# Query and output projections of the attention as plain fp32 products instead of three fp32r products of high and low parts

## The diff under test

The query projection multiplies `w_att[:, 0]` with a single fp32 tile `xnT`, and the output projection multiplies a single fp32 tile `oT` with `w_att[:, 3]`: four products each where there were twelve. ScalarE's copies out of PSUM stay and now write these fp32 tiles. The two VectorE subtractions of a turn (`tokens_low`, `output_low`) and the splitting of the two weights at the start of each layer (two ScalarE copies, two VectorE subtractions) are gone. Waits on `xnTl` and `oTl` become waits on `xnT` and `oT`. The order of all other work in the turn is as it was.

```diff
-            xnTh, xnTl = (ab(own(n), [P, 2, SEQ], F32R) for n in ("xnTh", "xnTl"))
+            xnT = ab(own("xnT"), [P, 2, SEQ])
...
-            oTh, oTl = (ab(own(n), [P, 2, SEQ], F32R) for n in ("oTh", "oTl"))
-            wh, wl = (ab(own(n), [P, 2, 2, D], F32R) for n in ("wh", "wl"))
+            oT = ab(own("oT"), [P, 2, SEQ])
...
-            q_parts = [(wh, xnTh), (wh, xnTl), (wl, xnTh)]
-            o_parts = [(oTh, wh), (oTl, wh), (oTh, wl)]
...
                 def project_q(i, r):
-                    wait(pe, q("xnTl"), i + 1)
+                    wait(pe, q("xnT"), i + 1)
...
                     for hf in range(HALF):
-                        for n, (w_, x_) in enumerate(q_parts):
-                            for k in range(2):
-                                mm = pe.matmul(pj[:, hf * SEQ:(hf + 1) * SEQ], w_[:, 0, k, hf * P:(hf + 1) * P],
-                                               x_[:, k, :], start=n == 0 and k == 0, stop=n == 2 and k == 1)
+                        for k in range(2):
+                            mm = pe.matmul(pj[:, hf * SEQ:(hf + 1) * SEQ], w_att[:, 0, k, hf * P:(hf + 1) * P],
+                                           xnT[:, k, :], start=k == 0, stop=k == 1)
...
                 def project(i):
-                    wait(pe, q("oTl"), i + 1)
+                    wait(pe, q("oT"), i + 1)
...
                     for t in range(TPB):
-                        for n, (o_, w_) in enumerate(o_parts):
-                            for k in range(2):
-                                mm = pe.matmul(pj[:, t * D:(t + 1) * D], o_[:, k, t * P:(t + 1) * P], w_[:, 1, k, :],
-                                               start=n == 0 and k == 0, stop=n == 2 and k == 1)
+                        for k in range(2):
+                            mm = pe.matmul(pj[:, t * D:(t + 1) * D], oT[:, k, t * P:(t + 1) * P], w_att[:, 3, k, :],
+                                           start=k == 0, stop=k == 1)
...
-                    act.activation(xnTh[:].rearrange("p k n -> p (k n)"), tp[:], ACT.Copy).then_inc(S(q("xnT")), 1)
+                    act.activation(xnT[:].rearrange("p k n -> p (k n)"), tp[:], ACT.Copy).then_inc(S(q("xnT")), 1)
...
-                    act.activation(oTh[:].rearrange("p k n -> p (k n)"), tp[:], ACT.Copy).then_inc(S(q("oT")), 1)
+                    act.activation(oT[:].rearrange("p k n -> p (k n)"), tp[:], ACT.Copy).then_inc(S(q("oT")), 1)
...
                 wait(act, q("w_in"), 64)
-                for n, w in enumerate((0, 3)):
-                    act.activation(wh[:, n], w_att[:, w], ACT.Copy).then_inc(S(q("wh")), 1)
...
-                def tokens_low(i):
-                    wait(dve, q("xnT"), i + 1)
-                    dve.tensor_tensor(xnTl[:].rearrange("p k n -> p (k n)"), tp[:],
-                                      xnTh[:].rearrange("p k n -> p (k n)").bitcast(F32), ALU.subtract
-                                      ).then_inc(S(q("xnTl")), 1)
-
-                def output_low(i):
-                    wait(dve, q("oT"), i + 1)
-                    dve.tensor_tensor(oTl[:].rearrange("p k n -> p (k n)"), tp[:],
-                                      oTh[:].rearrange("p k n -> p (k n)").bitcast(F32), ALU.subtract
-                                      ).then_inc(S(q("oTl")), 1)
...
-                    wait(dve, q("wh"), 2)
-                    for n, w in enumerate((0, 3)):
-                        dve.tensor_tensor(wl[:, n], w_att[:, w], wh[:, n].bitcast(F32), ALU.subtract)
```

More of the change, by code:

```diff
@@ L180, in wait @@
             eng.wait_ge(S(name), value)
-        PER_LAYER = dict(w_in=64, wh=2, cleared=3, ctx_in0=4 * BATCH, ctx_in1=4 * BATCH)
+        PER_LAYER = dict(w_in=64, cleared=3, ctx_in0=4 * BATCH, ctx_in1=4 * BATCH)
         PER_LAYER.update((n, 4 * BATCH) for n in ("s_mm", "mx"))
         PER_LAYER.update((n, 2 * BATCH) for n in ("bn", "mv", "sT_mm", "exp", "pv_mm", "oR"))
-        PER_LAYER.update((n, BATCH) for n in ("var", "rstd", "xn", "xnT_mm", "xnT", "xnTl", "k_mm", "kTh", "kTl", "kBh",
+        PER_LAYER.update((n, BATCH) for n in ("var", "rstd", "xn", "xnT_mm", "xnT", "k_mm", "kTh", "kTl", "kBh",
                                               "kPl", "v_mm", "vt", "q_mm", "qh", "ql", "mxT_mm", "mxT", "turn_mm",
-                                              "rsum", "on", "oT_mm", "oT", "oTl", "proj", "x_out"))
+                                              "rsum", "on", "oT_mm", "oT", "proj", "x_out"))
         block = ctx.enter_context(nc.Block())
@@ L420, in tokens_T @@
                     if not early(i, 1):
-                        wait(pe, q("xnTl"), i)
+                        wait(pe, q("xnT"), i)
                     if not early(i, 3):
-                        wait(pe, q("oTl"), i - 2)
+                        wait(pe, q("oT"), i - 2)
                     elif i == 2:
@@ L487, in maxima_T @@
                     wait(pe, q("mx"), 4 * i + 4)
-                    wait(pe, q("xnTl"), upto(i + 2))
+                    wait(pe, q("xnT"), upto(i + 2))
                     if last(i, BATCH):
-                        wait(pe, q("oTl"), i - 1)
+                        wait(pe, q("oT"), i - 1)
                     for t in range(TPB):
@@ L544, in output_T @@
                     if last(i, BATCH):
-                        wait(pe, q("oTl"), i)
+                        wait(pe, q("oT"), i)
                     for t in range(TPB):
@@ L924, in body @@
                     if router:
-                        if there(i - 1):
-                            output_low(i - 1)
                         if there(i + 3):
@@ L938, in body @@
                             largest(i + 1, 2)
-                        if there(i + 2):
-                            tokens_low(i + 2)
                         if there(i + 1):
```

## The computation

```python
def attention(x, ctx, g, wq, wk, wv, wo):       # x: 32 x 256 x 256, ctx: 32 x 77 x 256, fp32, 16 heads of 16
    n = layernorm(x)
    q, k, v = n @ wq.T, ctx @ wk.T, ctx @ wv.T  # layer 0 adds a bias to each
    p = softmax(q @ k.T / 4)                    # per head
    return x + tanh(g) * ((p @ v) @ wo.T)       # layer 0 adds a bias
```

## The kernel as it stood

| | |
|---|---|
| Median of 3 runs | 2020.43 us (2017.74 to 2025.32) |
| Profiled execution, its own time / its span | 2026.71 us / 2024.9 us |
| TensorE products busy | 1666.6 us (82%), 15607 instructions |
| VectorE busy | 1355.9 us (67%), 3435 instructions |
| ScalarE busy | 1067.3 us (53%), 1888 instructions |
| GpSimd busy | 902.2 us (45%) |
| Chain that ended last | PE 45%, POOL 20%, issue 16%, DVE 8%, ACT 7%, DMA 3% |
| Granted TensorE clock, whole span | 0.906 of full speed |

### Profiler output for the unedited kernel

How to read it: one execution, slowest core, us unless ns; L and a number is a source line. 1 busy time by engine, 2 the same in 40 slices (tenths; PEclk the granted TensorE clock), 3 DMA queues, 4 the chain that set the end, 5 groups by cost and what they waited for, 6 DMA issues and landing times.

```text
span 2024.9 us, 46979 instructions
## 1 busy us (share of the span) xinstructions
PE 1666.6 (82%) x15607; PEld 1379.7 (68%) x15608; DVE 1355.9 (67%) x3435; ACT 1067.3 (53%) x1888; POOL 902.2 (45%) x1136
## 2 busy tenths in 40 slices
PE   5999999996488869999488888888885777777776
PEld 4777777775488858888356666666664677676765
DVE  4677777774956535555467666676645888888886
ACT  2566665664132223333144444444445888888886
POOL 2344333431377780000344444444415666666663
PEclk7999999997699989999779999999996888888888
DMA  5222122220043335555211111111100000000000
GB/s 158 65 66 74 57 74 64 63 65 1 31 151 130 127 112 156 157 158 157 84 39 36 38 40 38 42 34 37 42 4 1 22 16 21 16 16 21 16 21 21
DMA packets 123136, 124.85 MB, mean 62 GB/s; under 512 B 12096, under 2 KB 112448, under 8 KB 123072
## 3 DMA queue, kind: packets, MB, share of 16 engines
q1 hardware_dynamic: 110784, 90.42, 14.8%
q0 software_dynamic: 12288, 33.57, 5.2%
HBM read 61.03 MB, written 62.91 MB: 61 GB/s over the span
## 4 chain that ended last, share of the span: by engine, by line
PE 45%; POOL 20%; issue 16%; DVE 8%; ACT 7%; DMA 3%; POOLq 1%; SPq 0%; DVEq 0%; ACTq 0%
PE psum L1467 7%; POOL slot_x L1203 6%; PE psum L515 5%; PE psum L524 5%; PE psum L560 4%; POOL cv L1819 4%; PE psum L451 4%; ACT prob L714 3%; PE psum L464 3%; PE psum L1482 3%; PE psum L537 3%; POOL yg L1023 2%; DMA yg<-slot_y,idx 2%; PE psum L482 2%; PE psum L1448 2%
## 5 line engine op out<-in xcount | busy, mean ns | idle before, releaser
L714 ACT ACTIVATE prob<-psum 77x2048 f32<-77x2048 f32 x128 | 240.0, 1875 | 132.0 <-PE psum L515 131.1
L863 DVE TENSOR_REDUCE mx<-psum 128x8 f32<-128x616 f32 x256 | 204.2, 798 | 116.2 <-PE psum L482 115.6
L1819 POOL TENSOR_TENSOR cv<-cv,left 128x512 f32<-128x512 f32 x128 | 163.1, 1274 | 150.6 <-DVE cv L1642 150.6
L976 POOL TENSOR_TENSOR rstd<-var,half_neg 128x2 f32<-128x2 f32 x64 | 45.5, 712 | 333.0 <-DVE var L809 333.0
L993 POOL TENSOR_TENSOR kBh<-kTh,cst 128x308 fp32r<-128x308 f32 x128 | 87.8, 705 | 155.7 <-ACT kTh L681 63.9
L482 PE MATMUL psum<-kBh,qh 64*128 64x308 f32 x512 | 108.4, 419 | 59.2 <-DVE mx L863 55.4
L1736 ACT ACTIVATE cv<-psum,cb,cw 128x256 f32<-128x256 f32 x256 | 155.3, 607 | 0.0
L1467 PE MATMUL psum<-w_gu,xeT 128*128 x576 | 153.0, 389 | 0.0
L1203 POOL DMA_INDIRECT slot_x<-xb,sidx x128 | 129.9, 1015 | 45.5 <-issue 45.2
L1023 POOL DMA_INDIRECT yg<-slot_y,idx x128 | 124.8, 975 | 34.8 <-issue 34.8
L482 PEld LDWEIGHTS psum<-kBh,qh 64*128 64x128 f32 x512 | 49.5, 190 | 127.3 <-DVE mx L863 70.7
(11 more groups left out here) (236 smaller groups left out, 4971.2 us busy)
## 6 DMA issues: line engine op xcount, KB each, us to landing
slot_x<-zeros SPq DMA_DIRECT2D x32, 576.0 KB, 4.5
xe<-slot_x SPq DMA_DIRECT2D x144, 128.0 KB, 2.0
slot_y<-ye SPq DMA_DIRECT2D x144, 128.0 KB, 1.7
x<-in_x SPq DMA_DIRECT2D x32, 256.0 KB, 3.0
out<-x SPq DMA_DIRECT2D x32, 256.0 KB, 2.1
ctx<-in_ctxT SPq DMA_DIRECT2D x32, 154.0 KB, 3.0
slot_x<-xb,sidx POOLq DMA_INDIRECT x128, 2.4
w_dn<-in_We_down SPq DMA_DIRECT2D x2, 1024.0 KB, 6.2
```

Of the source, the lines that this page charges most:

```text
L714: act.activation(prob[0:CTX, HH * hf:HH * (hf + 1), :].rearrange("p h n -> p (h n)"), row_banks[0:CTX, :], ACT.Exp, scale=DK ** -0.5).then ...
L863: dve.tensor_reduce(mx[:, t, :].rearrange("p (g s r) -> p g s r", g=2, s=2)[:, :, :, 2 * hf:2 * hf + 2], pair.rearrange("p (g c) -> p g c" ...
L1819: pool.tensor_tensor(c, c, left[:, 2 * b:2 * b + 2, :], ALU.add).then_inc(S("conv"), 1)
```

## Measured

The edit cost 1.1% of the run time.

| | before | after |
|---|---|---|
| Median | 2022.88 us (4 runs) | 2042.18 us (2039.2 to 2054.13, 4 runs) |
| Ratio | | 1.0107, 95% interval 1.0057 to 1.0157 |
| Span of the profiled execution | 2024.9 us | 2037.4 us |

A forecast was written before the change was run, and what follows sets the result against it. The prediction took TensorE to bound layer 0's attention, and in layer 1 a two-turn loop also through GpSimd's gathers, their transfer, VectorE and the residual. 2020 + 29 + 14 - 3 = 2060 us, range 2040 to 2080.

The forecast's parts named there:

- The sum: Whole kernel: 2020 us plus 29 for layer 0 and 14 for layer 1, less 3 given back, makes 2060 us.
- The price of the fp32 products, 0.9 us a turn: Both projections of each turn: 0.5 us more for queries, 0.2 to 0.5 for output, perhaps 0.1 each for wider weights.
- 29 were forecast: Layer 0's attention: 0.9 us per turn, all on its path, 32 x 0.9 = 29 us more.
- Layer 1's 14 us: Layer 1's attention: gather loop hides one query and mostly one output projection per two turns; 16 x 0.9 = 14 us more.
- a projection at the low clock costs more: Layer 1: of the projections left on the chain, one runs at the low clock and costs more; no separate size given.
- The 3 us given back by VectorE and the weights: Two VectorE passes per turn and the weight splitting at each layer's start, removed, give back about 3 us.
- The way to the other side: Layer 1: both VectorE passes on the loop, longer products hidden; 44 us back against 29, 2005 us; chance of over 0.5% faster 0.06.

## Looking back

### Why the prediction was right, and where its sum was not

Direction and mechanism were right. Each of a layer's 32 batch elements is one turn of the pipeline, and in layer 0's attention TensorE is the path through the turn. There four fp32 products cost it more than the twelve fp32r products that they replace. That is the main cause of the measured 1.07% (0.57% to 1.57%, about 22 us): layer 0's turns (two kinds alternate) grew from 13.84 and 14.30 us to 14.38 and 14.90. With the change in layer 0 alone the kernel was slower by 0.85% (0.52% to 1.18%), 17 us; with the change in layer 1 alone by 0.28% (-0.01% to 0.57%), 6 us or perhaps none. The sum promised 40 us, and 2060 us where 2042.18 were measured: in the range of 2040 to 2080, but 2 us from its edge, and the loss itself was about half of what was forecast. The wide range held the time, not the sum. Two of the sum's terms were too large.

**The price of the fp32 products, 0.9 us a turn, was 0.64, of which 0.57 stayed.** The forecast took the 1.88 us of the value projection, eight fp32 instructions, as the price of eight anywhere, set it against the 1.42 us of the query projection and the 1.69 us of the output projection, and allowed 0.1 us more for each because the weights are 128 columns wide. Its terms add up to 0.9 to 1.2 us, of which it took the low end. But the 1.88 us hold about 0.15 us of hand-over: the value projection stands between products on 64 partitions, its first step took 0.28 us, its last 0.31, and those between 0.216. The new query projection runs at 0.216 us from its first step on and takes 1.73 us; the wide weights cost nothing. From the last start before a projection to the first start behind it, the queries went from 1.49 to 1.84 us, 0.35 us more, and the output from 1.74 to 2.03 us when VectorE's pass is out of both, 0.29 us more. Together that is 0.64 us, and 0.64 us is what layer 0's turns gained when only the products were changed (14.48 and 14.94 us). With the passes gone as well they gained 0.57 us, mostly since the output projection no longer starts 0.05 us late behind VectorE. The stage grew by 17.5 us where 29 were forecast. Removing only VectorE's passes left the turns at 13.74 and 14.29 us. So it is the products.

**Layer 1's 14 us were 0 to 6.** The same price was too high: the forecast charged it to half of the turns' projections, and 16 x 0.57 would have been 9 us. That much is there. In turns that are at the full clock throughout, layer 1's two kinds went from 14.21 and 15.75 us to 14.51 and 16.06, 0.3 us more each; 27 turns at that pace make 404 us with fp32r products (three kernels) and 412 to 413 with fp32 products (four kernels). The other half of the price disappears in waits that were there anyway; in turns 2 to 29 TensorE's idle time ahead of the score products and of the head outputs' transposes fell from 42.6 and 6.5 us to 35.5 and 1.9, as these groups of the two traces say (busy us, mean ns, then idle time and its releaser). Before:

```profile
L482 PE MATMUL psum<-kBh,qh 64*128 64x308 f32 x220 | 46.8, 422 | 42.6 <-DVE mx L863 42.5
...
L548 PE MATMUL psum<-cst,on 128*128 128x128 f32 x108 | 17.0, 280 | 6.5 <-DVE on L875 6.5
```

After:

```profile
L477 PE MATMUL psum<-kBh,qh 64*128 64x308 f32 x220 | 46.6, 420 | 35.5 <-DVE mx L843 35.5
...
L543 PE MATMUL psum<-cst,on 128*128 128x128 f32 x108 | 17.0, 280 | 1.9 <-DVE on L855 1.9
```

What paid the 8 us back was the clock, and it moved the other way than the forecast had assumed when it wrote that a projection at the low clock costs more. Layer 1's loop leaves TensorE idle while gathered rows come in, and its clock is at 1.2 GHz for short stretches. With twelve fp32r products a projection these made 44 to 48 us of turns 2 to 29 in three kernels, with four fp32 products 27 to 34 us in four. Turns that hold such a stretch are longer than the full-clock turns of their kind. Over 27 turns that excess was 19.4, 16.8 and 15.0 us with fp32r products and 9.2, 9.9, 8.8 and 10.3 us with fp32 products, and turns without such a stretch had next to none, at most 0.3 us in sum. So some 8 us of price met some 7 us of excess that was gone, and the whole of turns 2 to 29 was 421.8 to 426.3 us long with the one and 424.2 to 425.5 us with the other.

It is not the longer work as such that keeps the clock up: with two fp32r products added to each projection of layer 1, and both VectorE passes gone, TensorE's busy time rose by 15.7 us over the kernel with only the passes gone, more than the 10.7 us of the whole change, but the time at the lower clock did not fall (54.6 us against 47.8) and turns 2 to 29 grew by 7.7 us. Whether it is the kind of product or the number of instructions, which is smallest with fp32 products and was largest in that kernel, no run separates, and why is open.

**The 3 us given back by VectorE and the weights were about right.** The removal of the two passes alone (with the low part of tokens and head outputs replaced by the high part) gave 0.33% (0.01% to 0.65%), of which the two attention stages show only 2 us: in layer 0 the 0.05 us a turn at the start of the output projection, and in layer 1 nothing that repeats, since with fp32 products in that layer alone its stage took 485.7 us with the passes and 486.4 without. The start became 1.7 us shorter after the whole change, but with the change in layer 0 alone, where the weight splitting is gone too, it took 38.9 us against 38.8. So no run shows a gain from the missing splitting. The way to the other side, in which both passes lie on layer 1's loop and give 44 us back, is refuted by the same runs: VectorE's busy time fell by 73 us, and nearly all of it was slack.

### What to carry to other kernels

Take the price of a product from the distance between the starts of neighbours inside a run of equal ones, and add the hand-over to its neighbours by its place in the order; a whole piece of the chain holds both. Count from the last start before the piece to the first start behind it, before and after. Here three fp32r products of 256 columns (0.34 to 0.36 us) beat one fp32 product (0.43 us) on TensorE. Splitting the operands pays as long as the passes that do it lie on an engine with slack, and dropping such passes gains next to nothing there: 2 of about 2020 us in the attention stages here. Where a loop also idles, look at the turns at the full clock and at the excess of the others apart; their sum hid a price of 8 us here.

### What the runs showed of the hardware that I had not expected

In a loop with idle stretches, TensorE was at 1.2 GHz for less time with four fp32 products in the place of twelve fp32r products: 27 to 34 us against 44 to 48 us in 422 to 426 us, over seven kernels, while two more fp32r products a projection made it 54.6 in 432 us. That the kind of product does it, and not the smaller number of instructions, is not shown. And the width of the weights did not matter to an fp32 product: 0.216 us an instruction with 77 columns of weights and with 128.
